# A two-stage image block on one core: route layout per pair of images, a reordered gate stage, other banks for the second half's logits and two tiles for an affine step

**Profiler page.** How to read it: one execution, slowest core, us unless ns; L and a number is a source line. 1 busy time by engine, 2 the same in 40 slices (tenths; PEclk the granted TensorE clock), 3 DMA queues, 4 the chain that set the end, 5 groups by cost and what they waited for, 6 DMA issues and landing times.

```text
span 289.8 us, 6720 instructions
## 1 busy us (share of the span) xinstructions
PE 243.6 (84%) x2107; PEld 179.4 (62%) x2107; DVE 225.6 (78%) x547; ACT 172.6 (60%) x396; POOL 117.1 (40%) x198
## 2 busy tenths in 40 slices
PE   1322249999999989896999978999999999999993
PEld 1311225444445445674688866888888888888873
DVE  4988987792764923798468999798989898989873
ACT  2023374645855876674458677777676767576742
POOL 5433200220000000155246456757575757566673
PEclk9999999999999999999999999999999999999999
DMA  7997000000000000000000100010101010010101
GB/s 200 372 312 306 2 0 0 2 1 3 2 0 2 0 2 0 0 23 19 20 18 20 36 20 20 18 38 18 38 18 36 18 36 19 19 35 18 38 19 54
DMA packets 9482, 13.09 MB, mean 45 GB/s; under 512 B 733, under 2 KB 9053, under 8 KB 9333
## 3 DMA queue, kind: packets, MB, share of 16 engines
q1 hardware_dynamic: 9344, 12.43, 13.1%
q10 hardware_dynamic: 116, 0.38, 0.5%
HBM read 8.61 MB, written 4.19 MB: 44 GB/s over the span
## 4 chain that ended last, share of the span: by engine, by line
PE 31%; issue 26%; DVE 24%; POOL 10%; ACT 6%; DMA 1%; POOLq 1%; DVEq 0%; ACTq 0%
PE bank L1123 16%; POOL waves L408 4%; POOL waves L407 3%; DVE xp L942 2%; POOL prod L400 2%; DVE stats L684 2%; DVE qt L969 2%; PE bank L1133 2%; DVE t_im L961 2%; PE bank L1211 2%; ACT z_all L476 2%; PE bank L1173 2%; DVE eo L948 2%; PE bank L1254 1%; DVE t_re L960 1%
## 5 line engine op out<-in xcount | busy, mean ns | idle before, releaser
L399 POOL TENSOR_TENSOR prod<-t_re,t_im 128x256 f32<-128x256 f32 x32 | 23.4, 732 | 116.1 <-DVE t_re L962 116.1
L942 DVE TENSOR_SCALAR xp<-sq_v,later_sb 128x512 f32<-128x512 f32 x32 | 22.5, 704 | 28.0 <-ACT sq_v L558 14.0
L1123 PE MATMUL bank<-z_all,split_h 128*64 128x450 f16 (+2 forms) x320 | 39.4, 389 | 3.9 <-ACT z_all L476 3.9
L1254 PE MATMUL bank<-later_sb,prod 128*128 128x128 f32 x256 | 35.6, 282 | 0.6 <-POOL prod L400 0.6
L1211 PE MATMUL bank<-later_sb,eo 128*128 128x128 f32 x256 | 34.5, 277 | 0.4 <-DVE eo L950 0.2
L1264 PE MATMUL bank<-qt,later_sb 128*128 128x256 f32 x128 | 33.0, 381 | 0.5 <-DVE logit L904 0.5
L1211 PEld LDWEIGHTS bank<-later_sb,eo 128*128 128x128 f32 x256 | 31.1, 191 | 2.5 <-DVE eo L950 1.4
L588 ACT ACTIVATE folded<-bank,coef 128x128 f32<-128x128 f32 x32 | 11.8, 368 | 33.8 <-PE bank L1271 33.8
L1123 PEld LDWEIGHTS bank<-z_all,split_h 128*64 128x64 f16 x320 | 17.8, 113 | 22.6 <-issue 9.5
L1254 PEld LDWEIGHTS bank<-later_sb,prod 128*128 128x128 f32 x256 | 31.1, 192 | 1.0 <-POOL prod L400 1.0
L554 ACT ACTIVATE relu_v<-bank,w_max 128x512 f32<-128x512 f32 x32 | 22.8, 712 | 5.9 <-PE bank L1200 4.7
(11 more groups left out here) (157 smaller groups left out, 519.7 us busy)
## 6 DMA issues: line engine op xcount, KB each, us to landing
x_all<-in_x SPq DMA_DIRECT2D x8, 512.0 KB, 9.3
out<-x_all SPq DMA_DIRECT2D x32, 128.0 KB, 1.7
sp_t<-in_branch_s SPq DMA_DIRECT2D x1, 2560.0 KB, 14.9
later_sb<-in_later SPq DMA_DIRECT2D x1, 910.5 KB, 10.6
sym_all<-in_sym ACTq DMA_DIRECT2D x1, 292.5 KB
rwf_t<-in_branch_r SPq DMA_DIRECT2D x1, 256.0 KB, 10.2
early_sb<-in_early SPq DMA_DIRECT2D x1, 214.0 KB, 3.8
kan_sb<-in_kan ACTq DMA_DIRECT2D x1, 80.8 KB, 3.6
```

Source lines behind the costliest of these rows:

```text
L399: pool.tensor_tensor(prod[:, :, :, 0, :], halved[0][:, :, 0], halved[1][:, :, 1], ALU.subtract).then_inc(prod_ready, 1)
L942: dve.tensor_scalar(xp.rearrange("p t m -> p (t m)"), sq_v, star[:, 0:1], star[:, 1:2], ALU.mult, ALU.add).then_inc(xp_ready, 1)
L1123: last = mm(dst[:, :, rows_out, cols_out], w[:, t, :], pixels(z_all[:, b:b + 2, part, :])[:, :, rows_in, cols_in], start=(n == 0 and t in ...
L1254: last = mm(bank[1][:, odd * C:(odd + 1) * C], prod[:, m, odd].rearrange("p a s -> p (a s)"), pw2_t[:, m, :], start=(m == 0), stop=(m == 1))
```

**Old kernel.**

- three executions: median 291.27 us, 291.23 to 291.74 us
- the profiled execution, its own time: 291.62 us
- its span, first to last instruction: 289.8 us
- busy share of the span: PE 84%, weight loads 62%, DVE 78%, ACT 60%, POOL 40%
- chain that ended last: PE 31%, issue 26%, DVE 24%, POOL 10%, ACT 6%, DMA 1%

**Reference program.**

```
x = x + kan_gate(gn(x))           # gn: group norm, 32 groups of 4 channels
x = x + conv_block(gn(x))

kan_gate(v):   s = mean over pixels of v; s = kan_linear(s) -> silu -> kan_linear
               return v * sigmoid(s)[:, :, None, None]
kan_linear:    silu(s) @ base + (cubic B-spline bases of s) @ (spline * scaler)

conv_block(v): r = relu(1x1(v)); r = relu(1x1(r)); r = 1x1(r)
               s = relu(3x3(v)); s = 3x3(s)
               route_r, route_s = softmax over 4 filters of mean over pixels of r, of s
               xp = star_scale * relu(v @ w_pw1)**2 + star_bias     # 256 channels
               xs = irfft2(rfft2(xp) * (route_r . complex_weights))
               return (xp * (route_s . spatial_weights) + xs) @ w_pw2
```

**Patch.**

**Start and gate stage.** The load of the filter constants (`sym`) moves from ACT's queue to SP's, behind `later`. POOL scales the second layer's weights only after DVE has made its reciprocals (`inv_ready`), clears only the unused part of the new `rt_cols`, serves half 0's `places` before anything else, makes `split_l` only after the third right-hand side of half 0 (`kan_rhs0`), and turns to the filter constants after half 0's coefficients. On PE the filter products go behind half 0's first variances, the four filter transposes behind the first convolution tile, and extra matmuls whose results nobody reads (`stir`) stand between the steps. `group_means` also multiplies with `apart` = identity minus group matrix, so that the deviation from the group mean comes from PE. Two of the first four images of `z_high` go to DVE.

```diff
+            sp.dma_start(sym_all[:, :], sym).then_inc(in_sym, 16)
...
             pool.wait_ge(in_kan2, 16)
+            pool.wait_ge(inv_ready, 2)
...
-            pool.memset(rt_cols[:, :, :, :].rearrange("p b m c -> p (b m c)").bitcast(F32), 0.0).then_inc(rt_zeroed, 1)
+            pool.memset(unused, 0.0).then_inc(rt_zeroed, 1)
...
+            pool.wait_ge(kan_rhs[0], 3)
+            pool.wait_ge(split_hi, 1)
+            pool.tensor_tensor(split_l[:, :], split_src, split_h[:, :], ALU.subtract).then_inc(split_lo, 1)
+            pool.wait_ge(coef_ready[0], 1)
...
-            z_high(0)
+            z_high(0, (0, 1))
...
+            z_high(0, (2, 3))
             z_low(0)
...
+                for dst, w in ((gm_dev[half], apart), (gm_mean[half], group)):
+                    last = mm(dst, w, src, start=True, stop=True)
...
+            def stir(n):
+                for _ in range(n):
+                    mm(bank[1][:, 0:P], group, ident, start=True, stop=True)
...
+            pe.wait_ge(in_x[2], 16)
+            stir(8)
             group_means(0, 1)
+            stir(2)
             group_variances(0, 1)
+            stir(4)
...
+            stir(16)
             kan_sums(0, 1)
+            stir(5)
             group_means(0, 2)
+            stir(2)
             group_variances(0, 2)
+            stir(6)
```

```diff
-                    dve.tensor_copy(rt_part[part][:, :, :], src).then_inc(rt_ready, 1)
...
-                    steps.did(dve.tensor_copy(own, rt_part[part][:, :, :].rearrange("p (c m) b -> p c m b", m=2)))
+                dve.tensor_copy(own, src).then_inc(rt_ready, 1)
...
-            for g in REPEATS:
-                repeated_part(0, g)
+            repeated_part(0, 0)
+            repeated_part(0, 1)
...
+                    for s in range(2):
+                        start = BLOCK * (2 * j + s)
+                        last = mm(bank[3 + s][:, m * HW:(m + 1) * HW], route[start:start + BLOCK, m, :],
+                                  filters[start:start + BLOCK, (1 - s) * HW:(2 - s) * HW], start=True, stop=True)
...
+                if j == 0:
+                    turn_route(pair + 1, half)
```

```diff
-                    dve.wait_ge(xt_done, i)
+                    dve.wait_ge(xt_done, i - 1)
...
+                    if isinstance(i, int) and i == 4:
+                        pe.wait_ge(copied, 2)
+                    if isinstance(i, int) and i == 5:
+                        pe.wait_ge(logits_read, 2)
...
-                pe.wait_ge(sp_added, 3)
+                pe.wait_ge(relu_ready, 6)
                 logits(1)
```

More of the change, by code:

```diff
@@ L63 @@
 RIGHT_PART = [0, 1, 2, 0, 1, 0]
-STACK = 16
-REPEATS = [g for g in range(GROUPS) if g != LEFT_PART.index(LEFT_PART[g])]
-LOOP = 6
+BLOCK = 32
+LOOP = 7
 X_CHUNKS = 8
 HALF = NB // 2
+NPAIR = HALF // 2
 def pair_tap(p):
@@ L318, in pixels, with of_part @@
             return t.rearrange("p k (h w) -> p k h w", w=SIDE)
+        def of_part(half, part, last):
+            rows = rt_cols[:, half].rearrange("p m (q g f) b -> p (m q) g (f b)", q=4, f=NF)
+            first = LEFT_PART.index(part)
+            return rows[:, :, first, :] if last is None else rows[:, :, first + 1:last + 1, :]
         kan_bank = [bank[6], bank[7]]
-        gm_var, gm_mean, kan_hid, kan_out = ([b[:, n * HALF:(n + 1) * HALF] for b in kan_bank] for n in (0, 2, 4, 6))
+        gm_var, gm_dev, gm_mean, kan_hid, kan_out = ([b[:, n * HALF:(n + 1) * HALF] for b in kan_bank] for n in (0, 1, 2, 4, 6))
         block = ctx.enter_context(nc.Block())
@@ L691, in channel_stats @@
                 m_e, m_o, v_e, v_o = (stats[:, images, n] for n in (1, 4, 2, 5))
-                steps.settle()
-                steps.did(tt(t0[:, images], m_e, m_o, ALU.add))
+                dve.wait_ge(stats_in[half], HALF)
+                tt(t0[:, images], m_e, m_o, ALU.add).then_inc(gm_in[half], 1)
                 steps.did(tt(t1[:, images], m_e, m_o, ALU.subtract))
@@ L696, in channel_stats @@
                 steps.settle()
-                dve.tensor_scalar(mean[:, images], t0[:, images], 0.5, None, ALU.mult).then_inc(gm_in[half], 1)
+                dve.wait_ge(gm_in[half], 1)
+                steps.did(dve.tensor_scalar(mean[:, images], t0[:, images], 0.5, None, ALU.mult))
                 steps.then(dve.scalar_tensor_tensor(out=t3[:, images], in0=t1[:, images], scalar=0.25, in1=t1[:, images],
@@ L781, in z_coefficients @@
                 steps.did(tt(cza, ca, small[:, 7, images], ALU.mult))
-                steps.then(tt(t1[:, images], cb, g_mean[:, images], ALU.subtract))
-                tt(czb, t1[:, images], small[:, 7, images], ALU.mult).then_inc(coef_ready[half], 1)
+                tt(czb, g_mean[:, images], small[:, 7, images], ALU.mult).then_inc(coef_ready[half], 1)
                 dve.wait_ge(coef_ready[half], 1)
+                steps.settle()
             statistics(0, HALF)
@@ L920, in routing_part @@
+                steps.then(tt(by_filter, by_filter, rt_max[:, 1].unsqueeze(2).broadcast_to(over), ALU.mult))
             def routing_part(half, part):
-                g = LEFT_PART.index(part)
-                own = rt_cols[:, half_of(half), :, g:P:STACK].rearrange("p b m c -> p c m b")
-                src = rt_res if part else logit
+                own = of_part(half, part, None)
+                left = rt_res.rearrange("p (q f) b -> p q (f b)", f=NF)
+                src = left if part else logit.rearrange("p (q f) b -> p q (f b)", f=NF)
@@ L933, in routing_part, with halves @@
-                    steps.then(tt(rt_res, src, rt_part[part][:, :, :], ALU.subtract))
-                else:
-                    dve.tensor_copy(own, src.rearrange("p (c m) b -> p c m b", m=2)).then_inc(rt_ready, 1)
-            def halves(i):
+                    steps.then(tt(left, src, own, ALU.subtract))
+            def halves(i, p):
                 dve.wait_ge(sq_ready, i + 1)
-                if not isinstance(i, int) or i >= 1:
-                    dve.wait_ge(xt_done, i)
-                dve.tensor_scalar(xp.rearrange("p t m -> p (t m)"), sq_v, star[:, 0:1],
+                if not isinstance(i, int) or i >= 2:
+                    dve.wait_ge(xt_done, i - 1)
+                dve.tensor_scalar(xp[p].rearrange("p t m -> p (t m)"), sq_v, star[:, 0:1],
@@ L1140, in _ @@
             second_pointwise(0)
+            pe.wait_ge(filt_cols, 2 * GROUPS)
+            for n in range(4):
+                last = pe.transpose(bank[4].bitcast(BF16)[:, n * P:(n + 1) * P], f_cols[:, n, :], ident_b[:, :])
+            last.then_inc(filt_done, 1)
             taps(1, 0, 0, 5)
```

336 lines of the change are left out of this document (162 added, 174 removed).

**Estimate beforehand.** Bounds by stage: DVE's gate-stage chain, PE in the convolution, PE's waits in rounds 3 to 5, DVE in rounds 8 to 12, PE in the loop. Terms sum to 13.0 us; 291.62 - 13.0 - 0.35 gives 278 us, range 273.5 to 284.

**After the run.** New time over old: 0.9478, so faster.

| | before | changed |
|---|---|---|
| runs, us | 291.23 to 292.13, median 291.50 (4) | 274.66, 274.68, 277.84, 278.29, median 276.26 |
| ratio, 95% interval | | 0.9478 [0.9393, 0.9562] |
| profiled execution, us (span) | 291.62 (289.8) | 274.68 (272.8) |

The forecast was 278.0 us, range 273.5 to 284. The changed kernel's times lie in two groups 3.3 us apart. Its second set of five runs (274.19 to 274.86, median 274.56, ratio 0.9421 [0.9405, 0.9437]) has the lower group alone.

What follows compares the result with a forecast made beforehand.

Steps and rivals of the forecast that it cites:

- more is had: Rival: no hold by `split_l`, no wait in half 1, the whole loop and rounds gains: 275 us, chance 0.08.
- Start: Gate stage start: POOL after DVE's reciprocals, loads become the bound, half 0's statistics end at 12.5 instead of 16.46: 3.9 us.
- `split_l`: Half 0's second spline layer: moving it saves 1.7 us, less 0.5 if it holds the first coefficient product.
- Small steps: Gate stage: new order of single small steps (clamp, coefficients, last product) saves 0.3 us in all.
- z on two engines: Before the first convolution: two of four z images move from ACT to idle DVE, saving 1.0 us.
- Convolution: Warm PE saves 2.9 us, less 1.3 of added work and waiting: net 1.6; shorter ACT repeats save 0.8 separately.
- half 1's chain binds: Rival: in the convolution half 1's right-hand sides come too late, the 2.9 us is lost to waits: 281 us, chance 0.15.
- Rounds 3 to 5: PE's 3.06 us of waits around half 1's logits go, less 0.9 for transposes waiting for qt: 2.2 us.
- Rounds 8 to 12: DVE is full; two 0.50 us copies go, fewer, shorter ACT repeats give about 0.5: 1.5 us.
- Loop: 17 rounds, PE full: route matmuls only every other round save 0.5 us; nothing else on ACT or DVE counts.
- The rival "slower": Loop: freed `xp` may let DVE's steps fall beside POOL's, 0.94 us longer a round: 294 us, chance 0.03.
- The rival "PE stays at 1.2 GHz": Gate stage: the 2.9 us stay and slow extra matmuls add 4.5 on the chain: 285.4 us, chance 0.07.

Runs made afterwards that it cites:

- the run with the sooner start: Changed kernel with PE's extra matmuls begun at the first constants (ten), then six instead of eight behind the third image load: 274.00 to 274.26 us in four executions, 275.5 and 275.8 in two.
- the second profile: Profile from running the changed kernel again with no edit: 274.56 us (274.19 to 274.86).
- with one tile: Changed kernel with one tile for the affine step again and the old wait for the transposes of the image before: 276.30 us.
- the early split: Changed kernel with `split_l` no longer waiting for the spline layer's last step, as before the change: 278.50 us (276.92 to 279.31).
- the logits' old place: Changed kernel with half 1's logits back ahead of the transform, in bank 6, the two affine tiles kept: 278.96 us (276.25 to 281.98).
- the two kernels whose first passes start at 4.4 us: Changed kernel with extra matmuls from the first constants on, alone (274.00 to 275.8 us) and together with `split_l` in two halves (median 273.57 us).
- POOL's start as before: Changed kernel with POOL not waiting for DVE's reciprocals and clearing all of the route tile; load order kept: 279.75 us.
- shorter groups: Changed kernel with three groups of extra matmuls cut from 8, 16 and 5 to 6, 10 and 2: 273.83 to 280.10 us, median 277.57.
- `split_l` late: Changed kernel with `split_l` waiting for half 0's coefficients, and PE for it only ahead of the first tile's second pass: 275.35 us.

**Why the prediction was right, and where its steps were off.**

The likeliest case came about in kind: no stage went against its sign. All eight rows of the table came out at or above the forecast's size, six of them above, by 0.4 to 1.1 us. The time lies 1.7 us under the forecast by the median. That it lies so near is in part luck: no execution took 276.3, the median lies between two groups, and the lower one, where the sum applies, is 3.4 us under the forecast. There the time is that of the rival "more is had" (275 us), though not for its reasons alone: the hold by `split_l` came as charged.

- *Start* (3.9 forecast, 4.8 had): the upper bound. The fear that PE's first extra matmuls hold the mean was half right: at the lower level they put it off to 12.44, 0.7 us behind the statistics, as the run with the sooner start shows by gaining 0.4. The loads were undersized: moving 292 KB off their way is worth 1.6 us at the first load, not 0.8 at the fourth.
- *`split_l`* (1.7 less 0.5): exact in both parts, each shown by undoing it.
- *Small steps* (0.3): 0.8 in the first profile, 1.4 in the second, where no sum stood behind slow passes. Undersized, as I costed the moved steps and not the waits between them: DVE's listed waits for PE and ACT in that stretch fell from 1.43 us to 0.77 in the second profile.
- *z on two engines* (1.0): 1.0.
- *Convolution* (1.6): undersized by some 0.6. The first tile lost 2.6 us, which is the forecast 2.9 less 0.2 for the extra passes in it. But the 0.4 of waiting for half 1's mean and the rival "half 1's chain binds" didn't come: the only wait in PE's rows there is 0.49 us for ACT ahead of the fifth tile, as before the change. The repeats' 0.79 went whole (two repeats took 0.94 us).
- *Rounds 3 to 5* (2.2): 2.8. The transposes wait 0.70 us for `qt`, where I charged 0.9. The step on `xp` of image 5 was idle: with one tile the gain is the same. The logits' new place gives it; with the old one 3.7 us are lost, part of them to slow matmuls.
- *Rounds 8 to 12* (1.5): 1.9. The second copy of each part is gone; `xp` still waits for ACT 0.24 us at image 13 and 0.90 at image 14.
- *Loop* (0.5, "the freer `xp` gains nothing"): the step that failed, with 1.6 had. The route's matmuls do cost less (0.18 us from start to start in every other round instead of 0.12 in each, so 0.03 a round or 0.5 over 17), but with one tile none of it reaches the time: the transposes then start 1.01 us behind the transform, against 0.92 before the change, and so give it back. With two tiles 1.6 us are had, so the loop's gain needs the second tile; what the routes alone are worth beside it wasn't run. "PE is full" was read as "nothing on DVE counts", yet PE's rows hold waits too short to be listed as idle, such as the transposes' for `qt`.
- *The rival "slower"* had the mechanism with the wrong sign: freeing `xp` moves DVE's steps against POOL's, and the new place is the better one, by 0.3 us of DVE's time a round.
- *The rival "PE stays at 1.2 GHz"* isn't one outcome for the kernel but for an execution: in two profiled ones the extra passes ran at the lower level until 29 us and held the chain for 3.9 and 4.1 us (4.5 was the price in the rival), while the first tile, the rival's other 2.9 us, was at the upper level.

**What to carry to other kernels.**

Filler matmuls kept TensorE's level up here in most executions, but those that stood ahead of a due step ran at the lower level in some and held it: put them where nothing is queued behind them, at the start, and leave few long waits after that. A POOL instruction belongs beside DVE work that it doesn't hold (here the statistics); look for like steps of unlike duration. Where an engine is "full", compare the starts of its steps from round to round before calling the others free.

**What the runs showed that I had not expected.**

- PE worked without a gap from 9.3 us on and stayed at 0.226 us a pass until 29 us in two profiled executions (the early split, the logits' old place); in others the passes were at 0.14 us or less by 12.4 or 14.3 us. Which it will be isn't explained here. The twelve executions of the two kernels whose first passes start at 4.4 us lie between 272.99 and 276.72; that such a stretch is gone from them is not shown, as one of each was profiled.
- The granted clock is shown as 1.00 in that stretch, which lies ahead of the first entry in the trace's list of levels, and as 0.50 to 0.63 in later ones with the same durations.
- An idle PE of 2.08 us (POOL's start as before), 2.30 us (shorter groups) and 2.74 us (the logits' old place) was followed by matmuls at the lower level; one of 2.14 us (`split_l` late) and one of 2.59 us (logits in 2.37 us) was not. And the level fell at 17.1 us in the first profile, where PE's rows list no wait since 8.90, and at 14.3 us in the run with the sooner start, 2.3 us after a wait of 1.52. So the length of a wait doesn't settle it here; what does is open.
- A memset on POOL, which reads nothing, holds a DVE cast (1.75 us for 0.22).
